# S4D convolution on TensorE: a head's nine tap products in one row, the products on the states between its two rotations

**Profile.** One profiled execution on the slowest core, in us unless ns is written; L12 is line 12 of the kernel. 1 busy time (PEld: TensorE's weight loads), 2 busy tenths in 40 slices (PEclk: granted clock), 3 DMA queues, 4 the chain that ended last, 5 costly groups with the idle time before them and its releaser, 6 DMA issues.

```text
span 1061.8 us, 21582 instructions
## 1 busy us (share of the span) xinstructions
PE 1055.1 (99%) x8088; PEld 1021.5 (96%) x8088; DVE 848.8 (80%) x1263; ACT 717.8 (68%) x1260; POOL 28.7 (3%) x79
## 2 busy tenths in 40 slices
PE   9999999999999999999999999999999999999998
PEld 7999999999999999999999999999999999999997
DVE  7899887878698787878778787876588888888886
ACT  5756545755748566566557567465598888888885
POOL 0000000000000000000000000000010000000000
PEclk9999999999999999999999999999999999999999
DMA  8578769697977889778896979878798879798873
GB/s 294 200 248 279 238 224 295 189 310 245 294 229 255 246 271 296 242 264 250 258 290 199 290 248 303 239 246 284 239 366 295 346 282 340 291 323 319 302 265 127
DMA packets 164747, 284.63 MB, mean 268 GB/s; under 512 B 10979, under 2 KB 125860, under 8 KB 149284
## 3 DMA queue, kind: packets, MB, share of 16 engines
q1 hardware_dynamic: 164644, 283.26, 79.4%
HBM read 193.96 MB, written 89.26 MB: 267 GB/s over the span
## 4 chain that ended last, share of the span: by engine, by line
PE 96%; DMA 2%; DVE 1%; ACT 0%; issue 0%; SPq 0%; DVEq 0%; ACTq 0%
PE acc L1846 37%; PE acc L2006 25%; PE acc L1852 18%; PE acc L1774 6%; PE acc L1818 5%; PE acc L2041 3%; PE acc L1784 2%; DMA wq_raw<-state_scratch 1%; DMA x_raw<-x_t 1%; PE acc L1951 0%; DVE x_sb L1294 0%; DVE u_lo L1137 0%; PE acc L1810 0%; DVE f_lo L1137 0%; ACT u_hi L715 0%
## 5 line engine op out<-in xcount | busy, mean ns | idle before, releaser
L1846 PE MATMUL acc<-xt_hi,w_pair 128*128 128x256 f32 x1680 | 212.4, 278 | 0.6 <-issue 0.6
L1846 PE MATMUL acc<-xt_hi,v_hi 128*128 128x256 f32 x896 | 212.8, 278 | 0.2 <-ACT acc L715 0.2
L1846 PE MATMUL acc<-xt_hi,v_lo 128*128 128x256 f32 x896 | 212.4, 277 | 0.0
L1846 PEld LDWEIGHTS acc<-xt_hi,w_pair 128*128 128x128 f32 x1680 | 202.0, 188 | 1.3 <-issue 0.8
L1846 PEld LDWEIGHTS acc<-xt_hi,v_hi 128*128 128x128 f32 x896 | 168.4, 188 | 0.6 <-ACT acc L715 0.4
L1846 PEld LDWEIGHTS acc<-xt_hi,v_lo 128*128 128x128 f32 x896 | 168.5, 188 | 0.0
L2006 PE MATMUL acc<-u_hi,f_hi 128*128 128x512 f32 (+1 forms) x320 | 129.0, 403 | 0.3 <-DVE u_lo L1137 0.3
L715 ACT ACTIVATE acc<-acc 128x512 f32<-128x512 f32 x93 | 54.0, 581 | 102.8 <-PE acc L1852 97.7
L2006 PE MATMUL acc<-u_lo,f_hi 128*128 128x512 f32 (+1 forms) x320 | 118.3, 370 | 0.0
L2006 PE MATMUL acc<-u_hi,f_lo 128*128 128x512 f32 (+1 forms) x320 | 118.2, 369 | 0.0
L1852 PE MATMUL acc<-xt_lo,v_hi 128*128 128x256 f32 x768 | 104.2, 277 | 0.0
(11 more groups left out here) (201 smaller groups left out, 2165.3 us busy)
## 6 DMA issues: line engine op xcount, KB each, us to landing
w_pair<-weight_scratch SPq DMA_DIRECT2D x71, 1024.0 KB, 5.7
x_scratch<-x_sb SPq DMA_DIRECT2D x32, 1024.0 KB, 8.9
out<-out_sb SPq DMA_DIRECT2D x63, 512.0 KB, 4.7
x_raw<-x_t SPq DMA_DIRECT2D x30, 1024.0 KB, 9.5
u_raw<-x_scratch SPq DMA_DIRECT2D x14, 2048.0 KB, 11.7
wq_raw<-state_scratch SPq DMA_DIRECT2D x16, 1024.0 KB, 8.1
a_raw<-lora_a SPq DMA_DIRECT2D x128, 64.0 KB, 3.1
b_raw<-lora_b SPq DMA_DIRECT2D x128, 64.0 KB, 2.1
```

Of the source, the lines that this page charges most:

```text
L1846: pe.matmul(by_row(bank_part(bank, i)), w[:, k, i, :], hi[:, k, :, :], start=opens and i == 0 and k == 0 and s == 0, stop=False, skip_grou ...
```

**Timings so far.**

- three runs: 1062.09 us median, 1061.26 to 1062.46
- profiled execution, span: 1061.8 us
- PE busy: 1055.1 us (99%)
- DVE busy: 848.8 us (80%)
- ACT busy: 717.8 us (68%)
- granted TensorE clock: 1.000
- PE's waits in the whole span, by the view of waits: 5 entries, the longest 1.5 us, in the first layer
- a head in the convolution: 4.62 us of PE
- ACT in a head, by durations: `u_hi` 1.04, `out_sb` 1.05, `f_hi` 0.83, `s_hi` 0.42 + 0.31, `s_raw` 0.28 + 0.28 + 0.26
- DVE in a head, by durations: `out_sb` 1.32, `s_lo` 0.41 + 0.29, `u_lo` 1.22, `f_lo` 0.95

**Reference program.**

```python
# x: (128, 64, 1024) f32; an adapter id and a length for each of the 128 sequences
x = x + (einsum('bsd,od->bso', x, W) + bias + lora_B[id] @ (lora_A[id] @ x))   # first layer
dtA = (-exp(log_A_real) + 1j * A_imag) * exp(log_dt)[:, None]                  # 64 heads, 64 states
K = 2 * einsum('hn,hnl->hl', Ct, exp(dtA[:, :, None] * arange(1024))).real
y = irfft(rfft(x, 2048) * rfft(K, 2048))[..., :1024] + x * D[:, None]          # causal convolution
x = x + y * (arange(1024) < length[:, None])                                   # second layer
```

**Modification.** In each head from 1 to 62 `taps_across` and `taps_odd` follow `taps_even` directly; then come the first rotation, `from_states` of the head before, and the second rotation. Before, `from_states` stood ahead of the first rotation and the two tap groups between the rotations. Heads 0 and 63 keep their order, and so do the instructions of ACT, DVE and POOL.

```diff
             for h in range(1, heads - 1):
                 states(h)
                 if h > 1:
                     taps_even(h)
-                from_states(h - 1)
-                rotate(h, 0)
                 taps_across(h)
                 taps_odd(h)
+                rotate(h, 0)
+                from_states(h - 1)
                 rotate(h, 1)
             last = heads - 1
             states(last)
```

**Effect.** Change in run time: -0.2%.

The kernel after takes 1060.45 us (median of 20 runs, 1058.91 to 1061.69) against 1062.22 us (20 runs, 1061.18 to 1063.47): ratio 0.998, 95% interval 0.9974 to 0.9986.

What follows compares the result with a forecast made beforehand. PE was taken to bound the convolution at 4.62 us a head. From 1062.1 us, 0.4 us of early waits were taken off and 0.75 us of loss at the end added, giving 1062.4 us, range 1061.2 to 1064.0.

Steps and rivals of the forecast that it cites:

- TensorE's 4.62 us a head: Convolution, second rotation to second rotation: no wait in it, no product added or removed, so time moves only through PE waits.
- 0.4 us of short waits gone in the first heads: First heads: about 0.4 us of short PE waits should go, as states are wanted later.
- 0.75 us lost at the end: Head 62: low states queue behind the moved masked write until 1053.9, so PE loses about 0.75 us.
- a time within 0.2% of before: Whole kernel: time within 0.2% of the kernel before, chance 0.84.
- a gain of over 0.2%: Whole kernel: faster by over 0.2%, chance 0.04.
- DVE and ACT have room: Each head: masked write starts 1.6 us later, `f_hi` 0.86 us later; DVE's 4.19 and ACT's 4.47 us of work still fit.
- forecast at least 0.29: DVE, each head: `f_lo` ends at most 4.46 us after the rotation; the next head's `states` start at 4.75.
- The state copy ahead of the first rotation: ACT, each head: slips by about 0.7 us, still ends some 0.3 us early, as that rotation comes 0.3 us later.
- The way to a slower time that the prediction named: ACT or DVE late in every head, 0.1 us for each of 62: 1068.6 us; slower by over 0.2% had chance 0.12.

**Why the prediction was wrong.**

**What failed.** The prediction was 1062.4 us, 1061.2 to 1064.0; the kernel took 1060.45. The step that failed is that it took TensorE's 4.62 us a head as fixed: "The change adds and removes no product, so time moves only if PE begins to wait, or stops waiting." It put a change in the pace of the products at nothing, with no reason but their equal count. Time moved where no wait did. The main cause of the 1.8 us gained is that TensorE runs the same products closer together in the new order: 4.573 us a head against 4.620, or 2.9 us over the 62 heads with the new order (62 x 0.0467). In the profile, PE's busy time fell from 1055.1 to 1052.6 us with the same 8088 matmuls.

**It is the order alone.** With the two orders run by TensorE alone behind the end of the kernel, eight periods of each in one execution, no semaphore between the products and 0.00 us of DVE, ACT and POOL beside them, a period took 4.620 and 4.573 us again. With the order of before kept and only DVE's masked write moved away from the taps between the rotations, they kept their slow paces (rotation to rotation 1.61 us in both). The Trainium skill states, in "SBUF — State Buffer", section "SBUF: two separate sides", that PE never waits for another engine at its SBUF port; here the paces beside busy engines and alone agree to the nanosecond in a period.

**Which products.** All times here are from a product's start to the next one's start. Before, the six taps between the rotations took 1470 ns (314, 231, 236, 228, 233, 228), and `from_states` behind `taps_even` 1062 (171 to 185 each). After, the six taps in the row of nine take 1360 and `from_states` behind the rotation 1131, of which 85 are what a rotation adds to the product behind it, which the taps carried before. That is 2532 against 2491, 41 of the 47 ns; most of the rest is in `states` (1131 against 1127).

**What could be read from the trace before.** `taps_even` ran at 226 ns a product and the other taps, of the same width, at 228 to 236. Two paces for one form, in every head alike and with no wait, were in the timeline. The prediction summed the starts of rotations and never asked why they differ.

**The edges.** Forecast were 0.4 us of short waits gone in the first heads. The four periods from head 0 to head 4 (by second rotations) took 18.49 us before and 18.03 after, 0.46 less, of which 4 x 0.047 = 0.19 is pace; so 0.27 us of waits went. Forecast was 0.75 us lost at the end, where the low states of head 62 queue behind the masked write; measured 0.66, with TensorE idle 0.65 us there. Both held within 0.15 us. With the missing term the prediction's sum would be 1062.2 - 2.9 - 0.4 + 0.75 = 1059.7. The median is 1060.45, 0.8 above it; the interval of the ratio puts the gain at 1.5 to 2.8 us, and this sum's gain of 2.5 lies within it.

**What luck there was.** The prediction gave 0.84 to a time within 0.2% of before, and 0.17% came. That does not bear out its account: the pace alone is 0.27% (2.9 of 1062.2), and the loss at the end took part of it back. To a gain of over 0.2% it gave 0.04, with no mechanism that could make one.

**The room.** That DVE and ACT have room for a masked write and an `f_hi` that come later held: the only wait of PE for them that the view of waits adds in the convolution is the 0.7 us at the end. `f_lo` was done 0.67 us ahead of need (forecast at least 0.29). The state copy ahead of the first rotation slipped by about 0.5 us, not 0.7, and stood ready at 965.32 for a rotation at 965.97. The way to a slower time that the prediction named, 0.1 us lost in each of 62 heads because that room was read too large, did not come about. In the *old* order a write so late has no room, since `from_states` stands early in it: with the write moved there alone a head took 5.14 us, the whole kernel 1095.15.

**What to carry to other kernels.**

A TensorE that never waits can still be slower than it need be: compare start-to-start times of products of one form at different places of the stage, and take the smallest as the floor. If they differ in the same way in every pass, the order of the products is worth a trial; a short series of TensorE products alone, behind the end of the kernel, measures each order in one run. Here the better order was worth 1% of a head and 0.2% of the kernel. When a product that others wait for moves later, look at the last pass as well, where the queue behind it has nothing to hide under.

**What the runs showed of the hardware.**

A row of 512-column products, a weight load with each, settles at 226.7 ns (5440 / 24), one of 384 columns at 173.3 (4160 / 24), both at the full granted clock of 1.00: 13.3 ns above 512 / 2.4 and 384 / 2.4. The Trainium skill, "TensorE: Matmul & The Clock Gate", section "Back-to-back issue gap", gives about 131 ns a product for a sustained row of 512 columns, and N / 2.4 + 2.5 ns for an isolated warm gap, 215.8 and 162.5. The rows here are slower than either, and the measurement decides.

In mixed rows the pace is up to about 12 ns longer for a product, in a pattern that repeats from period to period: 171, 175, 177, 185, 176, 178 for `from_states` behind 512-column products, in the kernel and alone. It can fade within a row (236, 228, 233, 231, 227, 227 ns behind an extra 384-column product), and one extra 512-column product behind a rotation did not start it. With the rotations left out, TensorE alone took 4180 ns a period in the order of before and 4193 in that of after, so the advantage of the new order was gone. With one weight tile, one input without gaps and one output bank for all products but the rotations, the two orders took 4633 and 4620 ns. The rule behind this was not found.

A rotation, in plain f32, shows as two matmuls in the trace, 108 and 30 ns from start to start, and the first product behind it takes 85 ns more (258.3 against 173.3 at 384 columns).
